# High parts of the weights by a casting load of GpSimd's queue instead of casts on ScalarE and VectorE

**Profiler page.** One profiled execution on the slowest core, in us unless ns is written; L12 is line 12 of the kernel. 1 busy time (PEld: TensorE's weight loads), 2 busy tenths in 40 slices (PEclk: granted clock), 3 DMA queues, 4 the chain that ended last, 5 costly groups with the idle time before them and its releaser, 6 DMA issues.

```text
span 576.8 us, 8852 instructions; the slowest of 8 cores (561.5 to 576.8 us)
## 1 busy us (share of the span) xinstructions
PE 494.9 (86%) x3194; PEld 436.7 (76%) x3194; DVE 414.1 (72%) x789; ACT 233.6 (41%) x633; POOL 309.5 (54%) x261
## 2 busy tenths in 40 slices
PE   7799866777779977798799999797999999877996
PEld 5469854555557866797798989786989899757996
DVE  4697989999967679855567677755576776527773
ACT  3634600000026332534455555534555555425541
POOL 0184945555535837820557575770375756214992
PEclk9759979999998978898899999988899999957999
DMA  8942410000003324242234334242043342421501
GB/s 228 338 140 74 149 70 1 1 1 0 1 1 109 110 77 143 74 147 73 74 110 147 111 127 147 93 147 74 32 151 114 121 149 95 145 74 35 184 2 38
DMA packets 16363, 56.35 MB, mean 98 GB/s; under 512 B 2112, under 2 KB 2496, under 8 KB 16192
## 3 DMA queue, kind: packets, MB, share of 16 engines
q1 hardware_dynamic: 16320, 55.78, 28.7%
HBM read 55.25 MB, written 0.52 MB: 97 GB/s over the span
## 4 chain that ended last, share of the span: by engine, by line
PE 55%; DVE 28%; issue 10%; ACT 5%; DMA 1%; POOL 1%; DVEq 0%; SPq 0%; ACTq 0%
PE psum L1362 12%; PE psum L1303 8%; PE psum L344 7%; PE psum L326 6%; DVE w_hi L248 5%; PE psum L1316 4%; DVE r_inflow L767 4%; PE psum L868 4%; DVE a_neg_max L1193 2%; PE psum L1333 2%; PE psum L897 2%; DVE r_in_lo L676 1%; PE psum L341 1%; PE psum L1389 1%; PE psum L1394 1%
## 5 line engine op out<-in xcount | busy, mean ns | idle before, releaser
L237 POOL TENSOR_TENSOR w_lo<-raw,w_hi 128x512 fp32r<-128x512 f32 x192 | 262.4, 1397 | 212.0 <-ACT w_hi L243 195.4
L248 DVE CAST w_hi<-raw 128x512 fp32r<-128x512 f32 x96 | 73.2, 793 | 2.2 <-DMA raw<-in_weights 2.2
L1303 PE MATMUL psum<-a_h_hi,w_hi 128*128 128x256 f32 x192 | 56.3, 293 | 7.4 <-DVE a_h_lo L251 7.2
L1362 PE MATMUL psum<-a_c_hi,w_hi 128*128 128x256 f32 x192 | 57.8, 301 | 2.4 <-DVE a_c_lo L255 2.3
L243 ACT ACTIVATE w_hi<-raw 128x512 fp32r<-128x512 f32 x96 | 55.6, 622 | 1.5 <-DMA raw<-in_weights 1.5
L1303 PE MATMUL psum<-a_h_hi,w_lo 128*128 128x256 f32 x192 | 55.3, 288 | 0.0
L1362 PE MATMUL psum<-a_c_hi,w_lo 128*128 128x256 f32 x192 | 55.2, 287 | 0.0
L1303 PE MATMUL psum<-a_h_lo,w_hi 128*128 128x256 f32 x192 | 55.2, 287 | 0.0
L1362 PE MATMUL psum<-a_c_lo,w_hi 128*128 128x256 f32 x192 | 55.1, 287 | 0.0
L1303 PEld LDWEIGHTS psum<-a_h_hi,w_hi 128*128 128x128 f32 x192 | 37.6, 196 | 9.1 <-issue 6.4
L1362 PEld LDWEIGHTS psum<-a_c_hi,w_hi 128*128 128x128 f32 x192 | 37.4, 195 | 5.9 <-issue 3.5
(11 more groups left out here) (189 smaller groups left out, 1409.3 us busy)
## 6 DMA issues: line engine op xcount, KB each, us to landing
raw<-in_weights SPq DMA_DIRECT2D x96, 512.0 KB, 3.5
r_sel_r<-in_sel_r SPq DMA_DIRECT2D x1, 1024.0 KB, 19.5
x<-in_x SPq DMA_DIRECT2D x1, 512.0 KB, 4.8
r_m<-in_sel_v SPq DMA_DIRECT2D x1, 512.0 KB, 6.7
r_k_t<-in_sel_v SPq DMA_DIRECT2D x1, 512.0 KB, 8.3
r_gate<-in_ctx SPq DMA_DIRECT2D x1, 512.0 KB, 11.6
out<-x SPq DMA_DIRECT2D x2, 256.0 KB, 2.1
r_mix<-in_mix SPq DMA_DIRECT2D x1, 320.0 KB, 4.8
```

The lines of the kernel that those rows point to most:

```text
L237: nc.gpsimd.tensor_tensor(w_piece(n, 1, piece), raw_piece(n, piece), w_piece(n, 0, piece).bitcast(F32), ALU.subtract).then_inc(w_lo, 1)
L248: nc.vector.tensor_copy(w_piece(n, 0, 1), raw_piece(n, 1)).then_inc(w_hi[1], 1)
L1303: mm = nc.tensor.matmul(dst, wp[a][:, off + c * P:off + c * P + P], src[b][:, c, :], start=c == 0 and i == 0, stop=c == C - 1 and i == len ...
L1362: mm = nc.tensor.matmul(out_bank(c), wp[a][:, PIECE + c * P:PIECE + c * P + P], src[b][:, :], start=False, stop=last and c % 2 == 1 and i ...
```

**Starting point.**

| | before |
|---|---|
| time, median of 3 runs | 580.4 us |
| profiled execution: span of the slowest core | 576.8 us (the eight cores: 561.5 to 576.8) |
| PE busy | 494.9 us (86%) |
| DVE busy | 414.1 us (72%) |
| POOL busy | 309.5 us (54%) |
| ACT busy | 233.6 us (41%) |
| moved by DMA | 56.35 MB, 98 GB/s on average |
| chain that ended last | PE 55%, DVE 28%, issue 10%, ACT 5%; the casts of L248 5% |

**Computes.**

```python
def _block(x, state, ...):                       # E = 512, 32 heads of 16
    xa = _ln(x, ln1_w, ln1_b)
    ...                                          # five mixed inputs xk, xw, xv, xr, xg
    r, k, v = xr @ Wr.T, xk @ Wk.T, xv @ Wv.T
    g = silu(xg @ Wg.T)
    s = a + w_t * s                              # scan over 128 steps, a = k v^T
    x1 = x + (group_norm(out) * g) @ Wo.T
    rr = sigmoid(xr2 @ Wfr.T)
    kk = square(relu(xk2 @ Wfk.T))
    return x1 + rr * (kk @ Wfv.T)

def _cross_attention(q_in, kv_in, ...):          # D = 512, 16 heads of 128
    qh, kh, vh = q_in @ wq + bq, kv_in @ wk + bk, kv_in @ wv + bv
    kh, vh = concat(kh, bias_k), concat(vh, bias_v)
    weights = softmax(qh @ kh.T / sqrt(K))
    return (weights @ vh) @ wo + bo

def _forward(x, xf_1, xf_2, ...):
    x = x + _cross_attention(layer_norm(x), xf_1, ...)
    x = x + _cross_attention(layer_norm(x), xf_2, ...)
    h = gelu(layer_norm(x) @ w_fc1 + b_fc1) @ w_fc2 + b_fc2      # F = 2048
    return x + h
```

**Modification.** GpSimd issues a second load of each unit, from the same place in HBM, into the float32r tile of the high part, so that the DMA casts. The casts on ScalarE and VectorE are gone, with their semaphores. The first ten high loads are issued at the start of GpSimd's program; later ones two units ahead of the split (`HIGH_LEAD`), after waiting for that later unit's slot. GpSimd waits for both loads and subtracts as before. SyncE's loads of the raw units, the ring and `SPLIT_AT` are unchanged.

```diff
+HIGH_LEAD = 2
...
+    high_loaded = [sem(f"high_loaded{i}") for i in range(RING)]
-    w_hi = [sem("w_hi_act"), sem("w_hi_dve")]
...
-    def wait_raw(eng, n):
-
-        eng.wait_ge(raw_loaded[n % RING], 16 * (n // RING) + 16)
...
+    def load_high(pool, n):
+
+        wait_slot(pool, n)
+        nc.gpsimd.dma_start(w_high[n % RING][:, :], w_in[n]).then_inc(high_loaded[n % RING], 16)
+
     def split_low(pool, kind, number):
         for n in SPLIT_AT.get((kind, number), ()):
+            if RING <= n + HIGH_LEAD < len(UNITS):
+                load_high(pool, n + HIGH_LEAD)
+            pool.wait_ge(raw_loaded[n % RING], 16 * (n // RING) + 16)
+            pool.wait_ge(high_loaded[n % RING], 16 * (n // RING) + 16)
             for piece in range(2):
-                pool.wait_ge(w_hi[piece], n + 1)
                 nc.gpsimd.tensor_tensor(w_piece(n, 1, piece), raw_piece(n, piece), w_piece(n, 0, piece).bitcast(F32),
                                         ALU.subtract).then_inc(w_lo, 1)
-
-    def split_high_act(act, kind, number):
-        for n in SPLIT_AT.get((kind, number), ()):
-            wait_raw(act, n)
-            nc.scalar.activation(w_piece(n, 0, 0), raw_piece(n, 0), ACT.Copy).then_inc(w_hi[0], 1)
-
-    def split_high_dve(dve, kind, number):
-        for n in SPLIT_AT.get((kind, number), ()):
-            wait_raw(dve, n)
-            nc.vector.tensor_copy(w_piece(n, 0, 1), raw_piece(n, 1)).then_inc(w_hi[1], 1)
...
     def gpsimd(pool):
+        for n in range(RING):
+            s.load_high(pool, n)
         nc.gpsimd.memset(zeros[:, :, :], 0.0).then_inc(zero_ready, 1)
...
-        s.split_high_act(act, "rank", 0)
-        s.split_high_act(act, "mix", 0)
...
-        s.split_high_dve(dve, "fk", 0)
...
-        s.split_high_dve(dve, "fr", 0)
...
-            s.split_high_dve(dve, "head", g)
...
```

More of the change, by code:

```diff
@@ L358, in weights_and_keys @@
                   o_mm=o_mm, parts=parts, place_keys=place_keys, prepare_biases=prepare_biases, proj_mm=proj_mm,
-                  q_bias=q_bias, s_mm=s_mm, sel_ready=sel_ready, split_high_act=split_high_act,
-                  split_high_dve=split_high_dve, split_low=split_low, v_bias_lo=v_bias_lo, v_gone=v_gone, v_lo=v_lo,
+                  q_bias=q_bias, s_mm=s_mm, sel_ready=sel_ready, load_high=load_high, split_low=split_low, v_bias_lo=v_bias_lo, v_gone=v_gone, v_lo=v_lo,
                   v_s=v_s, value=value, value_high=value_high, value_low=value_low, wait_banks=wait_banks,
@@ L565, in scalar @@
         for n in range(1, len(MIXES)):
-            if n >= 2:
-                s.split_high_act(act, "mix", n - 1)
             if n + 1 < len(MIXES):
@@ L598, in scalar @@
         s.value_high(act, 0)
-        s.split_high_act(act, "group", 0)
         act.wait_ge(gn_var, 1)
@@ L603, in scalar @@
         s.value_high(act, 1)
-        s.split_high_act(act, "wo", 0)
         for c in range(C + 1):
@@ L622, in scalar @@
             nc.scalar.activation(c_sq[:, c, :], c_cen[:, c, :], ACT.Square).then_inc(c_squared, 1)
-        s.split_high_act(act, "norm2", 0)
         act.wait_ge(c_var, 1)
@@ L643, in scalar @@
         s.value_high(act, 7)
-        s.split_high_act(act, "fk", 0)
         for c in range(C):
@@ L651, in scalar @@
             nc.scalar.activation(key[:, c, :], BB[c], ACT.Relu).then_inc(fk_relu, 1)
-        s.split_high_act(act, "fr", 0)
         for c in range(C):
@@ L658, in scalar @@
             nc.scalar.activation(gate[:, c, :], BA[c], ACT.Sigmoid).then_inc(fr_gate, 1)
-        s.split_high_act(act, "fv", 0)
         for u in keys_made("fv", 0):
@@ L721, in vector @@
             blend(mix_x, seqs(sx, c), xa, V_MAAX, c).then_inc(mix_in, 1)
-        s.split_high_dve(dve, "rank", 0)
-        s.split_high_dve(dve, "mix", 0)
         dve.wait_ge(sel_ready, 2)
@@ L743, in vector @@
                 s.kv_low(dve, kv_raw)
-            if 1 <= n < 4:
-                s.split_high_dve(dve, "mix", n)
         for c in range(C):
@@ L783, in vector @@
         s.value_low(dve, 0)
-        s.split_high_dve(dve, "group", 0)
         dve.wait_ge(gn_dev, 1)
@@ L801, in vector @@
         s.value_low(dve, 2)
-        s.split_high_dve(dve, "wo", 0)
         s.key_low(dve, 3)
@@ L811, in vector @@
             nc.vector.tensor_tensor(c_cen[:, c, :], x[:, c, :], C_MEAN_B, ALU.subtract).then_inc(c_centered, 1)
-        s.split_high_dve(dve, "norm2", 0)
         dve.wait_ge(c_dev, 1)
@@ L861, in vector @@
             s.value_low(dve, u)
-        s.split_high_dve(dve, "fv", 0)
     def tensor(pe):
@@ L1127, in turn @@
             behind_probs, behind_context, behind_output, behind_mean, behind_var = KV_TURN[n]
-            s.split_high_act(act, "turn", n)
             if n:
@@ L1161, in head @@
                 s.value_high(act, u)
-            s.split_high_act(act, "head", g)
         for a in range(ATT):
@@ L1169, in scalar @@
         for j in range(FC):
-            s.split_high_act(act, "mlp", j)
             act.wait_ge(f_mm, j + 1)
@@ L1233, in turn @@
             behind_probs, behind_context, behind_output, behind_mean, behind_var = KV_TURN[n]
-            s.split_high_dve(dve, "turn", n)
             if n:
@@ L1288, in vector @@
         for j in range(FC):
-            s.split_high_dve(dve, "mlp", j)
             dve.wait_ge(g_hi, j + 1)
```

**After the run.** Run time went up by 20.6%.

The change makes the kernel much slower: 693.87 us median (692.46 to 697.15), against 578.04 us for the kernel before in the same comparison; the ratio is 1.206, with a 95% interval of 1.199 to 1.214. The ratio leaves out the slow runs, such as one of 597.69 us of the kernel before, so it is not the quotient of the two medians.

The account below looks back on a forecast made before the run. TensorE alternated with VectorE and ScalarE steps in heads, VectorE limited before the first head, and GpSimd would decide after the change. 580.4 - 8 (channel mixing) - 8 (heads) + 4 (start) = 568 us, range 552 to 592.

Parts of the forecast that it names:

- Heads: In about 16 heads, casts leaving the path save 0.66 us each, 10.6 us in all, of which 8 us were counted.
- Channel mixing and what surrounds it: In the channel mixing, two runs of four casts (4.64 and 4.62 us) leave VectorE's path; 8 of 9.3 us counted.
- GpSimd free to run eight units ahead: Splits no longer tied to the casts' order let GpSimd run up to eight units ahead; no separate time given.
- GpSimd's time as the limit: Heads lie 6.6 us apart and 1.6 units cost GpSimd 4.5 us, so an issue may take 1.3 us per unit.
- The rival forecast: In heads, issues of 2 us make GpSimd need 7.7 us, ending near 592 us; slower by over 2% had 0.25.
- Start: At the start, ten more loads (5.2 MB) share the DMA engines with x and the constants, costing 4 us.
- The MLP: GpSimd running up to eight units ahead should cover the MLP; no separate time given.

**Why the prediction was wrong.**

The main cause of the 116 us is that VectorE waits while GpSimd subtracts, and that a load issued by GpSimd turns a wait for one subtraction (1.3 us) into a wait for the whole burst of subtractions without a gap (2.5 us, over 5 us, in one place 11.7 us). With the casting loads and their issues left in place and the subtractions cut to 16 of 512 columns, the kernel took 541.5 us instead of 693.9. With SyncE issuing the second loads (without the cast, GpSimd adding instead of subtracting) and the rest of the change left, it took 585.8 us. With 88 tiny loads issued by GpSimd added to it, the kernel before took 639.4 us instead of 579.5. So issues on GpSimd cost 60 us where the casts stay, and taking them away gives back 108 us where the casts are gone. Neither number is VectorE's wait alone: with the tiny loads TensorE's weight loads also stood 23.4 us for low parts (3.0 us before), and with the loads on SyncE the bursts also start at other moments.

Point by point:

- **Heads, predicted 8 us faster: the two attentions became 94 us slower (129.2 and 124.8 us to 174.2 and 173.9).** The step that failed is the transfer of durations. The prediction counted 0.66 us per head for casts that leave the path, read in the kernel before as a gap between the scaled maximum and the probabilities of 2.39 us with casts and 1.73 us without, as if VectorE's other instructions kept their lengths when GpSimd's work moved; that they might grow was put at nothing. The untouched scaled maximum, an instruction of VectorE on two elements per partition in each head, grew from 0.5 to 2.7 us on average, 70 us in all. The reading had a slip too: the head taken as one without casts has a cast of 0.41 us in it, at 339.67 us, off the chain.
- **Channel mixing and what surrounds it, predicted 8 us faster: 6 us slower (85.7 to 91.9).** The two runs of casts did leave the path, but four squares of 1.34 us took 13.02 us behind eight subtractions with four issues among them. With the loads on SyncE and the subtractions at full length the stage took 82.2 us, 3.5 us less than before and not 8; with the subtractions cut short, 67.2 us. So most of the time that the casts took there was a wait for GpSimd, which does not leave with them.
- **GpSimd free to run eight units ahead: it did run ahead, and that was harmful.** An engine that runs ahead until its ring is full starts each time when a slot comes free. Here the slot comes free with the output product (181.0 us of waits on it), directly ahead of the scores, whose maximum is the next thing VectorE does. Holding the splits until the context's low part was written gave back 51 us (642.8 us).
- **GpSimd's time as the limit, with 1.3 us to spare per issue: the price was inside it, but GpSimd's time was not the limit.** An issue takes 0.57 us, and GpSimd is busy 50% of the span. The rival forecast, 592 us for issues of 2 us, failed on the same point: the price of an issue was not its own duration, it was what it does to VectorE.
- **Start, predicted 4 us slower: 13.5 us (76.1 to 89.6 to the first scan).** The mechanism that it named is there: the ten early loads share the DMA engines with the constants, and one that landed after 8.3 us landed after 21.6. With the second loads queued behind the constants on SyncE this stage took 71.1 us. But it is not all: with every load in place and the subtractions cut short the stage took 82.2 us, 6 us more than before, so the other 7 us went with the subtractions.
- **The MLP was expected to be covered by running ahead; its stage rose from 66.1 to 75.8 us,** as the low part of the activations (16 instructions) grew from 638 to 1274 ns on average: the same wait.

The wait could have been read in the kernel before. These lines show the first run of four casts on VectorE in the channel mixing (their durations in ns as min/median/max), and GpSimd beside them:

```profile
L248 DVE CAST w_hi<-raw x4: 418/1512/1527, 218.2 to 221.4; 128x512 fp32r<-128x512 f32 x4
```

```profile
218.43 11.27 POOL L237 TENSOR_TENSOR w_lo<-raw,w_hi 128x512 fp32r<-128x512 f32 x8 [11.13 <-ACT w_hi L243]
```

The first cast began before the subtractions and took 418 ns; the other three took about 1.5 us each, one subtraction more or less. The shortest cast of the kernel took 364 ns, so about 3 us of the 4.64 us that the prediction gave to these casts were a wait for GpSimd. In the same way the scaled maximum took 1.05 us in one of the two heads that it read, and 0.17 us where nothing was in its way.

Two suspicions fell on the way. The doubled traffic is not what costs: with all of it, and the subtractions cut short, the kernel took 541.5 us, less than the one before, although the start alone was 6 us longer. And it plays no part whether each subtraction carries a semaphore wait: adding one changed nothing (696.6 us), taking it from the kernel before made that one 1.1% faster.

The Trainium skill, "SBUF — State Buffer", section "Who interferes with whom", says that VectorE shares a pair of ports with GpSimd, as an exclusive lock held for an instruction's whole length, taken by VectorE's copies, casts and tensor-scalar operations in their fast modes and, against a GpSimd operation that reads SBUF, by its operations with two inputs in SBUF. The traces agree as to who waits: the row maximum and other instructions that read from PSUM kept their lengths (425 ns before and after), while the scaled maximum, the softmax denominators (225 to 592 ns on average) and the squares did not. As to how long, the kernel before agrees (the scaled maximum at most 1.06 us on any core, less than one subtraction), and the kernel after, where the wait spans several instructions of GpSimd, goes beyond one instruction's length. Why an issue has this effect, no run shows.

**What to carry to other kernels.**

Before giving GpSimd loads to issue, look whether it also runs long SBUF operations beside a VectorE that reads its operands from SBUF; if so, let another queue issue the loads, or keep issues out of the bursts (the second was not tried here). When a wait is taken from an engine, ask what its work will start on next, and what else starts at that moment; and price a change by the instructions that it does not touch too, since any that wait for the same engine can grow. Before a duration of a trace is counted as work, compare it with the shortest instruction of the same form: the casts here took 418 ns free and 1.5 us beside GpSimd. An engine that is idle half of the time can still set the kernel's time through those that wait for it while it is busy.

**What the runs showed of the hardware that was not expected.**

- Between GpSimd subtractions that follow each other without a gap, VectorE got in at 509 of 517 boundaries of the kernel before, and after the change at 20 of 518 once GpSimd had issued a load in that burst; the longest wait on the slowest core went from 1.2 us (a cast of 364 ns took 1527) to 11.7 us. The effect does not outlast GpSimd's idle time: in bursts that had no issue yet VectorE got in at 68 of 76, though ten issues had come before, some 26 us earlier for most of them. It needs no large load either: with 4 bytes per partition VectorE got in at 64 of 322.
- What counts is an earlier issue in the burst, not the boundary at an issue: at the boundary ahead of a further issue VectorE got in at 25 of 174, ahead of a burst's first issue, where subtractions stood before it, at 16 of 16.
- On one of eight cores, with the loads issued by SyncE, one product of VectorE sat out seven boundaries of a burst without any issue and took 9.52 us. No run explains it.
